# Modulation rows of two layers: one four-row product each, spread over the partitions through DRAM

### Which function is being tuned?

```python
mod = (_silu(L0_c) @ L0_wmod).reshape(L0_c.shape[0], 6, 1, -1)      # c: (4, 256), wmod: (256, 1536)
sa, ca, ga, sb, cb, gb = (mod[:, 0], mod[:, 1], mod[:, 2], mod[:, 3], mod[:, 4], mod[:, 5])
ga = (2 * (ga >= 0) - 1) * jnp.maximum(jnp.abs(ga), 0.25)
gb = (2 * (gb >= 0) - 1) * jnp.maximum(jnp.abs(gb), 0.25)
h = _layernorm(x, axis=-1) * (1 + ca) + sa
x = x + ga * _L0_attn_ref(h, ...)
h = _layernorm(x, axis=-1) * (1 + cb) + sb
x = x + gb * _L0_ffn_ref(h, ...)
...                                                                 # layer 1: the same with L1_c, L1_wmod
```

### What does the change do?

For each layer the four rows are made at once on four partitions (one per batch element), by two 512-column products over two contraction halves. The gates are clamped on four partitions, the shifts copied there; the result is stored to DRAM, and four loads that broadcast it fill the row tiles. Layer 1's rows are made in layer 0, in the pipeline's first turn behind its column product, with the weights loaded during setup; the row tiles of layer 1 are loaded at layer 1's start. The batch gates for the experts are stored from the same rows. The deleted lines of layer 1 include its own 1 MB weight load, its four products with their waits, both clamps and both copies.

```diff
-def mod_rows(pe, Y, wm, scb, j, m):
-    for b in range(B):
+GA_, SB_, CB_, GB_ = range(4)
+def mod_rows(pe, o, wm, scb):
+    for h in range(2):
         for t_ in range(T2):
-            ins = pe.matmul(Y[0:m, b // 2, (b % 2) * D:(b % 2 + 1) * D], scb[:, b, t_:t_ + 1].to_broadcast([P, m]),
-                            wm[:, t_, j * D:(j + 1) * D], start=t_ == 0, stop=t_ == T2 - 1)
+            ins = pe.matmul(o[0:B, h], scb[:, :, t_], wm[:, t_, 2 * h * D:2 * (h + 1) * D], start=t_ == 0, stop=t_ == T2 - 1)
     return ins
+def mod_gates(v, done, V, steps, o, rows, half):
+    both = o[0:B, 0:2].rearrange("p a (h d) -> p (a h) d", d=D)[:, GA_:GB_ + 1:GB_ - GA_]
+    gate(v, done, V, steps, both, rows[:, GA_:GB_ + 1:GB_ - GA_], half)
+def mod_shifts(act, o, rows):
+    act.copy(rows[:, SB_], o[0:B, 0, D:2 * D])
+    return act.add(rows[:, CB_], o[0:B, 1, 0:D], 1.0)
+def spread(sp, dst, rows, j, p, done):
+    sp.dma_start(dst, rows[:, j].partition_broadcast(p)).then_inc(done, 16)
...
 # layer 0, DMA queue of SyncE
+            sp.dma_start(wm1r, a["L1_wmod"].rearrange("(t p) n -> p t n", p=P)[:, :, 2 * D:6 * D]).then_inc(mod1r_in, 16)
+            sp.wait_ge(sa, SA(0, "r0"))
+            sp.wait_ge(sv, SV(0, "r0"))
+            sp.dma_start(dram["mod0"], mrow[0]).then_inc(rows_out, 16)
+            sp.wait_ge(rows_out, 16)
+            spread(sp, garow, dram["mod0"], GA_, DM, ga_in)
+            spread(sp, cbrow[:], dram["mod0"], CB_, P, shift_in)
+            spread(sp, sbrow[:], dram["mod0"], SB_, P, shift_in)
+            spread(sp, gbrow[:], dram["mod0"], GB_, P, gb_in)
+            sp.wait_ge(sa, SA(0, "r1"))
+            sp.wait_ge(sv, SV(0, "r1"))
+            sp.dma_start(dram["mod1"], mrow[1]).then_inc(rows_out, 16)
+            sp.dma_start(dram["gates"], mrow[1][:, GB_]).then_inc(rows_out, 16)
+            sp.wait_ge(rows_out, 16 * 3)
             for i in range(4, NW):
...
 # layer 0, VectorE, setup
+            v.wait_ge(st, ST(0, "r0"))
+            mod_gates(v, sv, SV, ("r0half", "r0abs"), Y, mrow[0], rhalf)
             stats_a(1)
             sigma(0)
-            v.wait_ge(st, ST(0, "ga"))
-            gate(v, sv, SV, ("gahalf", "gaabs", "ga"), Y[0:DM, 2:4].rearrange("p a n -> p (a n)"), flat(garow), flat(sign[0:DM]))
             scores(0)
...
 # layer 0, VectorE, in the turns
+                    if i == 6 and c == -1:
+                        v.wait_ge(st, ST(0, "r1"))
+                        mod_gates(v, sv, SV, ("r1half", "r1abs"), Y, mrow[1], rhalf)
-                        if c == 0:
-                            gate(v, sv, SV, ("gbhalf", "gbabs", "gb"), flat(gbrow[:]), flat(gbrow[:]), flat(tmp[:]))
...
 # layer 0, TensorE, setup and turns
             pe.wait_ge(wm_in[1], 16)
-            rows("ga", 2, Y[:, 2:4], DM)
+            mod_rows(pe, Y, wm[:, :, 2 * D:6 * D], scb[:, 0]).then_inc(st, 1)
             qk_a(0)
             v_a(0)
-            rows("cb", 4, Y[:, 0:2], P)
             scores_a(0)
             values_a(0)
-            rows("sb", 3, Y[:, 2:4], P)
-            rows("gb", 5, Y[:, 0:2], P)
...
                         mod_columns(pe, Y[:, 2, 0:4 * B], wm1, scb[:, 1], range(4)).then_inc(st, 1)
+                        pe.wait_ge(mod1r_in, 16)
+                        pe.wait_ge(sa, SA(0, "r0"))
+                        pe.wait_ge(sv, SV(0, "r0abs"))
+                        mod_rows(pe, Y, wm1r, scb[:, 1]).then_inc(st, 1)
...
 # layer 1, DMA queue of SyncE
-                (wm[:], a["L1_wmod"].rearrange("(t p) n -> p t n", p=P)[:, :, 2 * D:6 * D]),
...
+            spread(sp, garow[:], dram["mod1"], GA_, P, ga_in)
+            spread(sp, w["cb"][:], dram["mod1"], CB_, P, shift_in)
+            spread(sp, w["sb"][:], dram["mod1"], SB_, P, shift_in)
+            spread(sp, k["gbrow"][:], dram["mod1"], GB_, P, gb_in)
...
 # layer 1, TensorE, in its first turns
-            rows("ga", 0)
...
-                    rows("gb", 3)
...
-                    rows("sb", 1)
...
-                    rows("cb", 2)
```

More of the change, by code:

```diff
@@ L90, in build @@
             "gates": nc.dram_tensor("batch_gates", [B, D], F32).ap(),
+            "mod0": nc.dram_tensor("mod_rows0", [B, 4, D], F32).ap(),
+            "mod1": nc.dram_tensor("mod_rows1", [B, 4, D], F32).ap(),
         }
@@ L259, in layer0 @@
         rw1 = t("rw1", [P, 2, T2, 2, H0], F32R)
+        with ExitStack() as before_:
+            late2 = sb("mod_work", [P, 2, HT0 * 2 * D], F32, before_)
         rw2 = t("rw2", [P, 2, HT0, 2, D], F32R)
@@ L306, in layer0 @@
         slots = k["slots"]
-        sign = sbrow
         qk_raw, v_raw, o_raw = ex[:, 0:D], ex[0:DM, D:2 * D], sg[:, 0:2 * DM].rearrange("p (t m) -> p t m", t=T2)
@@ L316, in layer0 @@
         wm1 = tmp[:].rearrange("p b d -> p (b d)").rearrange("p (t n) -> p t n", t=T2)
+        late = late2[:, 1]
+        wm1r = late[:, 0:8 * D].rearrange("p (t n) -> p t n", t=T2)
+        mrow = [late[0:B, (8 + 4 * i) * D:(12 + 4 * i) * D].rearrange("p (j d) -> p j d", d=D) for i in range(2)]
+        rhalf = late2[0:B, 0, 0:2 * D].rearrange("p (j d) -> p j d", d=D)
         b1rows = stag
@@ L353, in layer0 @@
         G = Steps("mhalf ident0 ident causal0 causalf tri0 tri trib causal zerob onesb ipos place")
-        SV = Steps("state vones keep4 cum0 gwd nsum flag den g gflag omg coef gahalf gaabs ga wog downp gbhalf gbabs gb")
-        SA = Steps("silu b1 rb1 qkT vT woT eg sa ca cb sb gb sa1 ca1")
-        ST = Steps("wT cols ga cb sb gb mod1")
+        SV = Steps("state vones keep4 cum0 gwd nsum flag den g gflag omg coef r0half r0abs r0 downp wog r1half r1abs r1")
+        SA = Steps("silu b1 rb1 qkT vT woT eg sa ca r0 r1 sa1 ca1")
+        ST = Steps("wT cols r0 mod1 r1")
+        mod1r_in, rows_out, ga_in, shift_in, gb_in = sems("mod1_rest_in", "mod_rows_stored", "ga_rows_in", "shift_rows_in", "gb_rows_in")
         an, av, ap, aa, at = sems("norma_vec", "attn_vec", "norma_pool", "attn_act", "attn_pe")
@@ L602, in _ @@
             h_a(0)
+            act.wait_ge(st, ST(0, "r0"))
+            act.wait_ge(sv, SV(0, "r0abs"))
+            mod_shifts(act, Y, mrow[0]).then_inc(sa, 1)
             split(0)
@@ L607, in _ @@
             split(1)
-            act.wait_ge(st, ST(0, "cb"))
-            act.add(cbrow[:].rearrange("p b d -> p (b d)"), Y[:, 0:2].rearrange("p a n -> p (a n)"), 1.0).then_inc(sa, 1)
             split(2)
-            act.wait_ge(st, ST(0, "sb"))
-            act.copy(sbrow[:].rearrange("p b d -> p (b d)"), Y[:, 2:4].rearrange("p a n -> p (a n)")).then_inc(sa, 1)
             split(3)
-            act.wait_ge(st, ST(0, "gb"))
-            act.copy(gbrow[:].rearrange("p b d -> p (b d)"), Y[:, 0:2].rearrange("p a n -> p (a n)")).then_inc(sa, 1)
             for c in TURNS:
@@ L638, in _ @@
                         xn_a(c + 3)
+                    if c == -1 and i == 6:
+                        act.wait_ge(st, ST(0, "r1"))
+                        act.wait_ge(sv, SV(0, "r1abs"))
+                        mod_shifts(act, Y, mrow[1]).then_inc(sa, 1)
                     if 0 <= c < 4 and i in (0, 5):
@@ L745, in mod_b @@
                 v.wait_ge(ba, BA(c, "xn"))
-                v.wait_ge(sa, SA(0, "sb"))
+                if c == 0:
+                    v.wait_ge(shift_in, 16 * 2)
                 v.tensor_tensor(hB[:], hB[:], cbrow[:], ALU.mult).then_inc(bv, 1)
@@ L804, in result @@
                 if c == 0:
-                    v.wait_ge(sv, SV(0, "gb"))
+                    v.wait_ge(gb_in, 16)
                 v.tensor_tensor(tmp[:], bd(Y[:, 2:4].rearrange("p a n -> p (a n)")), gbrow[:], ALU.mult).then_inc(rv, 1)
@@ L828, in _ @@
             v.tensor_scalar(coef[:, 1, :], keep4[:], gv[:, 3:4], None, ALU.mult).then_inc(sv, 1)
+            v.wait_ge(st, ST(0, "r0"))
+            mod_gates(v, sv, SV, ("r0half", "r0abs"), Y, mrow[0], rhalf)
             stats_a(1)
             sigma(0)
-            v.wait_ge(st, ST(0, "ga"))
-            flat = lambda ap_: ap_.rearrange("p b d -> p (b d)")
-            gate(v, sv, SV, ("gahalf", "gaabs", "ga"), Y[0:DM, 2:4].rearrange("p a n -> p (a n)"), flat(garow), flat(sign[0:DM]))
             scores(0)
             newton_a(1)
-            v.wait_ge(sv, SV(0, "ga"))
-            v.wait_ge(sa, SA(0, "woT"))
-            v.tensor_tensor(wog[:], garow, woT.unsqueeze(1).to_broadcast([DM, B, D]), ALU.mult).then_inc(sv, 1)
             v.wait_ge(sp_, G(0, "place"))
@@ L847, in _ @@
                         combine(c + 1)
+                    if i == 0 and c == -1:
+                        v.wait_ge(ga_in, 16)
+                        v.wait_ge(sa, SA(0, "woT"))
+                        v.tensor_tensor(wog[:], garow, woT.unsqueeze(1).to_broadcast([DM, B, D]), ALU.mult).then_inc(sv, 1)
+                    if i == 6 and c == -1:
+                        v.wait_ge(st, ST(0, "r1"))
+                        mod_gates(v, sv, SV, ("r1half", "r1abs"), Y, mrow[1], rhalf)
                     if i == 0 and isF(c):
@@ L850, in _ @@
                     if i == 1:
```

(56 more changed lines are left out.)

### What did one profiled run look like?

One profiled execution on the slowest core, in us unless ns is written; L12 is line 12 of the kernel. 1 busy time (PEld: TensorE's weight loads), 2 busy tenths in 40 slices (PEclk: granted clock), 3 DMA queues, 4 the chain that ended last, 5 costly groups with the idle time before them and its releaser, 6 DMA issues. The chain is left out here.

```text
span 1381.6 us, 21045 instructions
## 1 busy us (share of the span) xinstructions
PE 1197.1 (87%) x7224; PEld 1057.1 (77%) x7224; DVE 828.1 (60%) x1718; ACT 550.6 (40%) x1011; POOL 541.4 (39%) x396
## 2 busy tenths in 40 slices
PE   4889999999999999982777888755999799999995
PEld 3668888888888888871666776644887699999994
DVE  1455776655445555545677888865555566666662
ACT  3335566544221111212253434423443355555552
POOL 2222334222200000006664224220567378888886
PEclk9869999999999999995888899966999899999998
DMA  7001110101109971113111000005444667767662
GB/s 260 31 19 40 35 46 17 46 16 28 35 20 136 166 121 39 40 28 132 32 31 47 16 15 15 31 16 169 157 165 155 169 149 161 162 163 169 148 122 39
DMA packets 107260, 116.99 MB, mean 85 GB/s; under 512 B 12574, under 2 KB 98046, under 8 KB 107058
## 3 DMA queue, kind: packets, MB, share of 16 engines
q1 hardware_dynamic: 63954, 70.94, 17.0%
q0 software_dynamic: 21552, 33.91, 11.2%
q10 hardware_dynamic: 21680, 11.16, 6.2%
HBM read 69.29 MB, written 46.55 MB: 84 GB/s over the span
## 5 line engine op out<-in xcount | busy, mean ns | idle before, releaser
L2274 POOL DMA_INDIRECT out<-expert_out,ew_idx x80 | 139.7, 1746 | 34.4 <-issue 20.4
L1315 POOL DMA_INDIRECT gathered<-ffn_out,slots x32 | 35.9, 1122 | 237.7 <-POOLq L251 226.3
L243 PE MATMUL X<-expert_hin,ew_h 128*128 128x320 f32 (+1 forms) x384 | 120.7, 314 | 2.4 <-DVE expert_hin L1877 1.7
L244 PE MATMUL X<-expert_hin,ew_h 128*128 128x320 f32 (+1 forms) x384 | 119.8, 312 | 0.0
L245 PE MATMUL X<-expert_hin,ew_l 128*128 128x320 f32 (+1 forms) x384 | 119.7, 312 | 0.0
L2283 POOL DMA_INDIRECT ew_gains<-batch_gates,ew_batch x80 | 90.4, 1131 | 43.9 <-issue 22.9
L650 ACT ACTIVATE f_parts<-X 128x512 fp32r<-128x512 f32 x66 | 35.8, 595 | 179.3 <-PE X L1153 179.3
L799 DVE TENSOR_TENSOR f_parts<-f_hid,f_parts 128x512 fp32r<-128x512 f32 x64 | 58.0, 907 | 81.6 <-ACT f_parts L571 81.5
L1145 PE MATMUL Y<-rw,f_hS 128*128 (+1 forms) x396 | 100.5, 402 | 0.0
L1163 PE MATMUL X<-rw,f_parts 128*128 (+1 forms) x264 | 93.9, 394 | 1.5 <-DVE f_parts L908 1.5
L2025 POOL DMA_INDIRECT expert_rows<-x,slot x64 | 66.5, 1038 | 58.2 <-DVE x L2135 38.5
(11 more groups left out here) (394 smaller groups left out, 3527.5 us busy)
## 6 DMA issues: line engine op xcount, KB each, us to landing
expert_rows<-a_mem ACTq DMA_DIRECT2D x1, 10320.0 KB, 91.1
ew_rows<-expert_rows SPq DMA_DIRECT2D x16, 645.0 KB, 4.5
ew_raw<-in_L_ffn_w_gate SPq DMA_DIRECT2D x16, 352.0 KB
ew_raw<-in_L_ffn_w_up SPq DMA_DIRECT2D x16, 352.0 KB
a_xn<-ffn_rows SPq DMA_DIRECT2D x33, 128.0 KB, 2.2
ffn_out<-f_hid SPq DMA_DIRECT2D x33, 128.0 KB, 1.7
staging<-in_L_ffn_w SPq DMA_DIRECT2D x8, 512.0 KB, 3.6
x_residual<-c_x SPq DMA_DIRECT2D x8, 512.0 KB, 2.9
```

What stands on the lines that cost most here:

```text
L243: pe.matmul(out, wh, xh, start=start, stop=False)
L244: pe.matmul(out, wh, xl, start=False, stop=False)
L2274: pool.indirect_dma_start(dram["out"], bass.IndirectOffsetOnAxis(idx[:, un.q, j:j + 1], 0), sw.out[:, un.q, j, :], None, compute_op=ALU.ad ...
```

### How long did it take before?

| | |
|---|---|
| median of 3 runs | 1385.8 us |
| the profiled execution, span on core 0 | 1381.6 us |
| TensorE matmul busy | 1197.1 us (87%) |
| TensorE weight load busy | 1057.1 us (77%) |
| VectorE busy | 828.1 us (60%) |
| ScalarE busy | 550.6 us (40%) |
| GpSimd busy | 541.4 us (39%) |
| mean granted TensorE clock | 0.916 |
| L149, the old row products: instructions | 128 (16 for each of eight rows) |

### What was expected?

TensorE was taken to set the pace through most of the kernel, but the order of work on TensorE and VectorE to count at the change. Layer 0's 2 us plus layer 1's 5.5 gave 7.5 us: 1378.3 us, range 1373 to 1385.

### Did it help?

About level: a run takes 0.23% less time than it did.

The changed kernel takes 1382.41 us (median of 18 runs, 1379.93 to 1385.99) against 1385.36 us before (18 runs): a ratio of 0.9977, 95% interval 0.9969 to 0.9986. It is 2.95 us faster. The profiled execution spans 1382.1 us, against 1381.6 us of the profiled execution before. Span and time differ by 1.7 us (1382.1 and 1383.84 for this execution), so the one before stands for some 1383.3 us, 2 us under its kernel's median.

The account below looks back on a forecast made before the run.

Parts of the forecast that it names:

- The product: Layer 0's first turn: layer 1's new product, behind the column product of 74.42 us, costs 7 us at 0.53 of the clock.
- layer 1's term: Layer 1: scores about 5.4 us earlier, following norm 5 to 7 us; only some adds up, counted as 5.5 us gained.
- layer 0's 2 us: Layer 0: 2 us kept of the setup's gain, with the late clamp on 128 partitions gone; everything behind is serial.
- the setup would gain some 7 us: Layer 0's setup: two removed products held TensorE 8.82 us before the first output product; some 7 us gained there.
- would give nearly all of it back: Layer 0: the new product's 7 us, then short clamps on VectorE and ScalarE before the next scores, return nearly all the gain.
- GpSimd's residual work might cap layer 1: Layer 1: GpSimd's residual work may limit the gain from earlier scores and norm; no separate size given.
- The way to slower: Broadcast loads delay layer 1's gathers some 7 us; layer 0's new wait costs 3 us net: about 1390 us; slower 0.07.

### Why was the prediction partly right?

The forecast was 7.5 us faster, 1378.3 us, in a range of 1373 to 1385; measured were 2.95 us faster, 1382.4 us. The sign and the range held, the size did not.

The main cause of the small gain: the change put two pieces of its own work where they stood in the way, and they gave back much of what the removed products had held. One is layer 1's new product in layer 0's first turn, 5.55 us on TensorE with a clamp behind it. With that product, its clamp and its copies moved into the setup, where the product ran in a gap of TensorE, the kernel took 1377.4 us, 0.9928 of the kernel before, against 0.9977 with them in the first turn. The other is the 2 MB of broadcast loads at layer 1's start, on the same DMA engines as the first gathers. With these loads alone held back until two chunks' gathers had landed it took 1376.6 us, 0.9936, and the reciprocal root of layer 1's first norm came 12.2 us behind the first gather instead of 15.9. By the traces the first piece cost 5.4 us at layer 1's first gather (619.5 us without it there, 624.9 with it) and the second 3.7 us. The times put both higher, at 6.8 and 5.7 us; the rest is not explained. No run has both edits, so whether the two gains add up is not shown. Nor do the two pieces account for all: with layer 0's half of the change alone, which has neither of them, the kernel took 1381.8 us, 0.9972, for it keeps layer 1's old products and load, and most of its lead of 6.9 us at the second chunk's residual addition was lost in layer 0's loop.

The product was in the forecast. What failed is the sum's other side: layer 1's term, counted at 5.5 us and measured at 1.6 us up to the fifth norm, and the step that layer 0's 2 us would be kept by all that follows.

Point by point:

- That the setup would gain some 7 us in front of the first output product was nearly right: the residual addition behind it came 5.6 us earlier (57.66 against 63.28 us).
- That layer 1's product, behind the product for layer 1's modulation columns, would give nearly all of it back was right: 5.55 us of the 7 us counted for it, and the values product of the first turn started at 81.00 us against 81.23.
- That 2 us of layer 0 would stay, since everything behind is serial, failed. At the second chunk's residual addition the lead was indeed 2.7 us. But layer 0's loop over the chunks behind it is not of fixed length: the same code took 233.9 to 239.6 us over the next six chunks, with a granted TensorE clock of 0.96 in the shortest and 0.92 in the longest, and the kernel before took 233.0 and 234.4 us in two executions, at 0.95. In the profiled executions the loop turned the lead of 2.7 us into a lag of 3.8 us at layer 1's first gather (624.9 against 621.1). Over whole runs the changed kernel was granted 0.903 to 0.911 of the clock, the kernel before 0.907 to 0.921. What brings on more half-clock stretches in the loop is not settled: kernels with the same layer 0 showed few and many. The Trainium skill ("TensorE: Matmul & The Clock Gate", section "Part 1: The HAM clock gate") has a clock of two levels, with the slow one as the default that activity releases, and a transition that varies from run to run. By that rule one code can show both; the traces agree as far as the same loop was granted 0.96 in one execution and 0.92 in another, and short windows show 1.00 and 0.50.
- Layer 1's 5.5 us was mis-sized: from its first gather to the fifth norm the changed kernel gained 1.6 us. The terms taken were the lengths of the removed products, at the clock that those products themselves had helped to keep. Without them the attention scores of layer 1's first chunk started 4.1 us earlier, counted from the first gather, but at a granted clock of 0.50 in place of 1.00 they took 3.95 us in place of 2.16. From the first norm's root to the fifth's the clock was 0.69 in place of 0.78, and the stretch fell only from 90.3 to 88.1 us. With products that nobody reads added in TensorE's gaps (and one gather issued later, which by itself changed nothing) the clock was 0.76 and the same stretch took 85.2 us, 5.1 us less than before.
- That GpSimd's residual work might cap layer 1 did not come out: the fourth norm's root did wait 2.7 us on GpSimd, behind a gather, but with that gather moved the fifth norm came no earlier.
- The way to slower, broadcast loads that hold up layer 1's gathers, was named with a price of some 7 us, and left out of the sum. The mechanism was there, at 3.7 us: with the loads held back a gather landed in 3.6 us instead of 6.5. It used up the 3 us that dropping the 1 MB weight load would have freed, and 0.7 us more. It belonged in the sum as a term.
- From layer 1's fifth norm to the end the two traces of the kernel before have 655.0 and 654.3 us, and the six with the new layer 0 have 651.7 to 653.6. The forecast has no term for this, and no run shows its cause.

### What carries over to other kernels?

Work that is moved off a path goes onto another engine's order: put it where that engine stands idle. The same product that cost its full length in a dependent chain cost nothing there: the second chunk's residual addition came at 93.7 us with it in the setup's gap, and at 95.0 us in a kernel that did not have it at all. A load that replaces a load is not free because nobody waits for it: look at which transfers with a waiter share the DMA engines at that moment, and hold the patient ones back. And taking work from TensorE in a stretch with gaps may halve its clock for what remains (the scores, at 0.50, took 3.95 us in place of 2.16), so price the remaining work at the clock that it will see.

### What was unexpected of the hardware?

Eight added products that nobody reads shortened layer 1's chunks by 2.8 us (88.0 to 85.2). One loop, unchanged, took between 233.9 and 239.6 us in four executions of kernels that differ only behind it. A copy-sized operation of VectorE (128x256, two inputs) took 0.43 us in layer 1's first chunk and 3.25 us in its second, in the run with one of layer 1's gathers issued later; beside the longer one GpSimd's residual product of 128x1024 was running.
